# Splitting the first expert's weights inside the front, and reordering two stages there

## The chip, the cores and the metric

The kernel runs on one core of one Trainium2 chip. The metric is the device time of one execution in microseconds (us). The engines are TensorE (PE, matmuls), VectorE (DVE), ScalarE (ACT), GpSimd (POOL) and SyncE (SP, which only issues DMAs); the text uses either name.

## What is computed

A transformer layer on 16 batches of 512 tokens of width 256: a linear attention and a mixture of 8 experts with two choices per token.

```python
h = layernorm(x) * (1 + ca) + sa
q, k, v = split(h @ Wqkv + bqkv);  q /= |q|;  k /= |k|
x = x + ga * ((q * sum_over_tokens(k * v)) @ Wout + bout)
h = layernorm(x) * (1 + cb) + sb
scores = softmax(h @ router_w);  weights, experts = top_k(scores, 2)
# per choice k and expert e: the first 1024 tokens that chose e
y = gelu(h[tokens] @ w1[e]) @ w2[e]                 # 256 -> 1024 -> 256
out = x + gb * (sum_k y_k * weight_k + bias)
```

## The kernel before

It has two parts, one after the other, and each engine's instructions are written out in order by hand. Engines wait on semaphores only.

**The front** (`attend_and_route`) goes through the 16 batches. A function `pipeline` walks rounds n = -3 to 17, and in each round calls each engine's stages in the order of a list; a stage with offset `off` works on batch m = n + off. All matmul operands are split into a high part in a rounded format (`_hi`, written by ScalarE or VectorE) and the rest (`_lo`, by VectorE), and three products replace one. The stages that matter here, by the names in the lists:

- PE: `q_lengths` (16 one-column matmuls into `ps_s`, L672), `ranks` (counts of tokens ahead, L714 to L719), `output` (24 matmuls into `ps_qo`, L685 to L687), `kv_sums` (L662), `x1_turn` (transposes, L696), `q_product` (L646 to L648), `route` (router logits, L704).
- DVE: `ranks_out` to `rows_out` (eight small instructions, L1032 to L1067, that give each token's row in the experts' input), `share_sums`, `first_weight`, `second_weight` (the choices' weights, L1017 to L1025, written into the tile `h2`), `scaled` (`h2c`, L968) and `shifted` (`h2`, L961), which make the experts' input rows, and `attended` (`x1`, L921), which waits for `output`. After `shifted` of a batch the semaphore `h2_ready` counts up.
- ACT: `norm2(0..3)` (`xn2`, L454), `norm1` (`xn`, L436), `x1_turned` (L518), `q_parts` (L526, L530).
- POOL: per batch `bias_added` and `x_gated` (DMAs), `labelled` (token numbers into `h2`), and `scatter`: eight indirect DMAs (L381), four for first choices (k = 0) and then four for second ones (k = 1), that write the rows of `h2` to `expert_in` in DRAM. `scatter(m)` waits for `h2_ready` of batch m.
- SP: loads and stores per batch (`ahead`), and, after round 11, the loads of the first expert's `w1_raw` and `w2_raw` (1 MB each).

**The experts** (`experts`) work through 32 blocks m of 512 rows, four blocks per expert: blocks 0 and 1 of an expert hold first choices, 2 and 3 second ones. At its start every engine waits for the front's last semaphores (`front_over`). SP loads block 0 once all k = 0 scatters have landed (`rows_landed`), then block 1, then the next expert's `w1_raw` and `w2_raw` (each once the part before has been split), then block 2. PE: `turn_x(m)` (8 transposes into `ps_x`, L1262), then for each of four pairs q `hidden(m, q)` (12 matmuls, L1276 to L1278) and `result(m - 1, q)` (24 matmuls, L1290 to L1292); `turn_x(m + 1)` stands behind `hidden(m, 0)`. At the first block of an expert PE waits for `w1_lo`, at the second for `w2_lo`:

```python
            if m % PER == 1:
                pe.wait_ge(w2lo_ready, m // PER + 1)
```

ACT: `gelu(m, q)` (L1233 and the high part L1237), `x_hi(m + 1)` behind pair 1 (L1218), `w1_top`, `w2_top` (L1223, L1228). DVE: `g_rest` (L1332), `x_lo` (L1314), `w1_rest`, `w2_rest` (L1319, L1324), results and sums. The front's tiles are given back before the second part, whose tiles take the same memory; `w1_raw` and `w2_raw` live throughout.

## Time and profile before

| what | value |
|---|---|
| median of 3 runs | 1169.64 us (1169.14 to 1172.21) |
| the profiled execution | 1170.49 us, of which its span is 1168.7 us |
| front, until the last `h2` | 0 to 382.8 us |
| no matmul, between the parts | 378.3 to 399.1 us |
| experts | 399.1 us to the end |
| TensorE busy over the span | 1101.6 us (94%) |
| mean granted TensorE clock | 0.97 |

The times of rows are microseconds from the span's start. A row of a timeline reads: start, duration, engine, line, operation, output<-inputs, count, and in brackets how long the engine had been idle before it and which instruction released it.

### The profile page before, as it was taken

The numbers are of one execution on the slowest core, as the hardware profiler recorded it, in microseconds if no ns is written. First come the engines' busy times: TensorE is split into PE (matmuls) and PEld (weight loads), VectorE is DVE, ScalarE is ACT, GpSimd is POOL, SyncE is SP. The second block draws the span as 40 slices with busy tenths as digits, with TensorE's granted clock in tenths as the row PEclk, the third lists the DMA queues.
The fourth block names the chain that finished last, engine by engine and source line by source line (L and its number), as shares of the span: only waits on it lengthen the run. The fifth ranks groups of instructions, "written<-read, shape, count | busy, mean of one in ns | idle before, by whom it ended". The sixth has DMA issues, their size and how long they took to land.

```text
span 1168.7 us, 19266 instructions
## 1 busy us (share of the span) xinstructions
PE 1101.6 (94%) x7158; PEld 982.5 (84%) x7158; DVE 614.9 (53%) x1519; ACT 558.0 (48%) x901; POOL 623.4 (53%) x661
## 2 busy tenths in 40 slices
PE   6897999999996299999999999999999999999995
PEld 4786888888886289999999999999999999999995
DVE  7476888888876245334434434434434543444332
ACT  4575767676753264345334434434444434443430
POOL 1023545354555732747557557575574664755744
PEclk9998999999996599999999999999999999999998
DMA  8995675766855623324323422432432432322311
GB/s 310 330 307 150 156 202 151 180 178 154 256 138 134 213 69 125 101 85 133 120 78 107 154 86 90 166 105 72 152 117 77 142 110 89 104 79 78 102 56 69
DMA packets 55581, 161.53 MB, mean 138 GB/s; under 512 B 11317, under 2 KB 19976, under 8 KB 53440
## 3 DMA queue, kind: packets, MB, share of 16 engines
q0 software_dynamic: 29184, 83.40, 26.1%
q1 hardware_dynamic: 26304, 76.91, 18.8%
q8 instruction: 57, 0.93, 0.3%
q14 instruction: 36, 0.29, 0.1%
HBM read 101.61 MB, written 67.83 MB: 145 GB/s over the span
## 4 chain that ended last, share of the span: by engine, by line
PE 86%; DVE 8%; DMA 2%; issue 2%; ACT 1%; POOL 0%; SPq 0%; DVEq 0%; POOLq 0%
PE ps_y L1290 10%; PE ps_y L1292 10%; PE ps_y L1291 10%; PE ps_h L1276 10%; PE ps_h L1278 10%; PE ps_h L1277 10%; PE ps_s L672 3%; PE ps_x L1262 2%; PE ps_s L704 2%; DVE x L921 2%; PE ps_kv L629 2%; DMA xt<-in_L_attn_x 2%; PE ps_kv L630 2%; PE ps_qo L685 2%; PE ps_kv L631 1%
## 5 line engine op out<-in xcount | busy, mean ns | idle before, releaser
L1332 DVE TENSOR_TENSOR g_lo<-g,g_hi 128x1024 fp32r<-128x1024 f32 x128 | 156.9, 1226 | 412.4 <-ACT g_hi L1237 412.4
L1233 ACT ACTIVATE g<-ps_h 128x1024 f32<-128x1024 f32 x128 | 131.5, 1027 | 415.0 <-PE ps_h L1278 415.0
L1290 PE MATMUL ps_y<-w_hi,g_hi 128*128 128x256 f32 x1024 | 291.6, 285 | 0.7 <-issue 0.7
L1292 PE MATMUL ps_y<-w_hi,g_lo 128*128 128x256 f32 x1024 | 288.5, 282 | 0.0
L1291 PE MATMUL ps_y<-w_lo,g_hi 128*128 128x256 f32 x1024 | 287.9, 281 | 0.0
L1187 POOL DMA_INDIRECT out_dram<-y,ids x128 | 136.6, 1067 | 208.7 <-DVE y L1350 174.8
L381 POOL DMA_INDIRECT expert_in<-h,row x128 | 135.5, 1059 | 170.0 <-DVE h L961 94.1
L1276 PE MATMUL ps_h<-xT_hi,w_hi 128*128 128x512 f32 x512 | 203.3, 397 | 2.5 <-DVE xT_lo L1314 2.5
L1278 PE MATMUL ps_h<-xT_hi,w_lo 128*128 128x512 f32 x512 | 202.9, 396 | 0.0
L1277 PE MATMUL ps_h<-xT_lo,w_hi 128*128 128x512 f32 x512 | 202.4, 395 | 0.0
L1290 PEld LDWEIGHTS ps_y<-w_hi,g_hi 128*128 128x128 f32 x1024 | 192.9, 188 | 4.9 <-issue 0.8
L1291 PEld LDWEIGHTS ps_y<-w_lo,g_hi 128*128 128x128 f32 x1024 | 193.1, 189 | 4.3
L1292 PEld LDWEIGHTS ps_y<-w_hi,g_lo 128*128 128x128 f32 x1024 | 192.6, 188 | 0.0
L1180 POOL DMA_INDIRECT so_far<-out_dram,ids x128 | 146.4, 1144 | 63.3 <-issue 36.7
L1172 POOL DMA_INDIRECT gb<-gates_dram,ids x128 | 154.6, 1208 | 38.5 <-issue 33.8
L1237 ACT ACTIVATE g_hi<-g 128x1024 fp32r<-128x1024 f32 x128 | 135.7, 1060 | 4.1
L1278 PEld LDWEIGHTS ps_h<-xT_hi,w_lo 128*128 128x128 f32 x512 | 96.9, 189 | 22.8
L1276 PEld LDWEIGHTS ps_h<-xT_hi,w_hi 128*128 128x128 f32 x512 | 96.9, 189 | 19.9 <-issue 2.8
L1277 PEld LDWEIGHTS ps_h<-xT_lo,w_hi 128*128 128x128 f32 x512 | 97.3, 190 | 17.2
L1343 DVE SCALAR_TENSOR_TENSOR y<-ps_y,share,gb 128x256 f32<-128x256 f32 x128 | 61.3, 479 | 16.0 <-PE ps_y L1292 16.0
L629 PE MATMUL ps_kv<-wqkv_hi,hT_hi 128*128 128x512 f32 x128 | 56.0, 437 | 13.7 <-DVE kv L875 13.5
L1262 PE MATMUL ps_x<-ident,xin 128*128 128x128 f32 x256 | 34.0, 277 | 20.8 <-DMA xin<-expert_in 20.8
(174 smaller groups left out, 1684.7 us busy)
## 6 DMA issues: line engine op xcount, KB each, us to landing
expert_in<-zeros SPq DMA_DIRECT2D x16, 1040.0 KB, 15.6
xin<-expert_in SPq DMA_DIRECT2D x32, 520.0 KB, 3.7
w_raw<-in_L_ffn_w SPq DMA_DIRECT2D x16, 1024.0 KB, 6.3
xt<-in_L_attn_x SPq DMA_DIRECT2D x16, 512.0 KB, 6.2
xt<-gates_dram POOLq DMA_DIRECT2D x16, 512.0 KB, 9.6
out_dram<-x SPq DMA_DIRECT2D x16, 512.0 KB, 5.2
out_dram<-gates_dram POOLq DMA_DIRECT2D x16, 512.0 KB, 7.5
gates<-gates_dram SPq DMA_DIRECT2D x16, 384.0 KB, 6.5
```

Of the source, the lines that this page charges most:

```text
L381: pool.indirect_dma_start(out=expert_in, out_offset=bass.IndirectOffsetOnAxis(ap=at, axis=0), in_=h2[:, par, j], in_offset=None, bounds_ch ...
L1172: pool.indirect_dma_start(out=gb[:, m % 2, j], out_offset=None, in_=gates_dram, in_offset=index(m, j, SEL)).then_inc(gb_in[m % 2], 16)
L1180: pool.indirect_dma_start(out=so_far[:, m % 2, j], out_offset=None, in_=out_flat, in_offset=index(m, j, TOK), bounds_check=B * T - 1, oob_ ...
L1187: pool.indirect_dma_start(out=out_flat, out_offset=index(m, j, TOK), in_=y[:, m % 2, j], in_offset=None, bounds_check=B * T - 1, oob_is_er ...
L1237: act.activation(g_hi[:, m % 2, 2 * q:2 * q + 2], g[:, q % 2], ACT.Copy).then_inc(ghi_ready, 1)
L1276: pe.matmul(to, w1_hi[:, w, c, fs], xT_hi[:, par, c], start=(c == 0), stop=False)
L1277: pe.matmul(to, w1_hi[:, w, c, fs], xT_lo[:, par, c], start=False, stop=False)
L1278: last = pe.matmul(to, w1_lo[:, w, c, fs], xT_hi[:, par, c], start=False, stop=(c == C - 1))
L1290: pe.matmul(to, g_hi[:, par, f, rows], w2_hi[:, w, f], start=(f == 0), stop=False)
L1291: pe.matmul(to, g_hi[:, par, f, rows], w2_lo[:, w, f], start=False, stop=False)
L1292: last = pe.matmul(to, g_lo[:, par, f, rows], w2_hi[:, w, f], start=False, stop=(f == FC - 1))
L1332: dve.tensor_tensor(g_lo[:, m % 2, 2 * q:2 * q + 2], g[:, q % 2], g_hi[:, m % 2, 2 * q:2 * q + 2].bitcast(F32), ALU.subtract).then_inc(glo ...
```

## The change

1. The first expert's `w1` is split in the front: tiles `w1_first_hi` and `w1_first_lo` live throughout and take the place of one of the two buffers in the experts. ACT makes the high part in two halves in round 12 (`first_top`, behind `norm1`), and DVE the rest, one half in round 12 and one in round 13 (`first_rest`, ahead of `attended`). SP's loads of the two weights move from behind round 11 to behind round 7.
2. The first expert's `w2` is split inside the first block: `w2_top(0)` behind `gelu(0, 2)`, `w2_rest(0)` behind `g_rest(0, 2)`.
3. On DVE `scaled` and the three weight stages go ahead of `ranks_out`; for batches 14 and 15 `shifted` goes right behind `rows_out` instead of behind `norm2_mean` of the next batch.
4. On PE `router_sums_of` and `q_lengths` go ahead of `ranks`.
5. SP issues block 1's load only when block 0's has landed.
6. The tiles `h2` and `row` are allocated earlier.

```diff
@@ attend_and_route, sync
-        for n in range(B - 4):
+        for n in range(B // 2):
             ahead(n)
         sp.dma_start(w1_raw[:, :, :], w1[0]...).then_inc(first_w_in, 16)
         sp.dma_start(w2_raw[:, :, :], w2[0]...).then_inc(first_w_in, 16)
-        for n in range(B - 4, B):
+        for n in range(B // 2, B):
             ahead(n)
@@ attend_and_route, scalar
+        def first_top(m, i, par):
+            if m == B - 4:
+                act.wait_ge(first_w_in, 32)
+                act.activation(first_w.hi[:, 0], w1_raw[:, 0], ACT.Copy).then_inc(first_w.hi_half, 1)
+                act.activation(first_w.hi[:, 1], w1_raw[:, 1], ACT.Copy).then_inc(first_w.hi_ready, 1)
-                       (second_modulated, 1), (share_parts, -1), (q_length, 0), (norm1, 3), (x1_turned, 0),
+                       (second_modulated, 1), (share_parts, -1), (q_length, 0), (norm1, 3), (first_top, 0), (x1_turned, 0),
@@ attend_and_route, tensor
-        pipeline(pe, [(x_turned, 2), (kv_tiles, 1), (second_turned, 1), (router_columns, 1), (ranks, -1),
-                      (router_sums_of, 0), (q_lengths, 0), (output, 0), (kv_sums, 1),
+        pipeline(pe, [(x_turned, 2), (kv_tiles, 1), (second_turned, 1), (router_columns, 1), (router_sums_of, 0), (q_lengths, 0),
+                      (ranks, -1), (output, 0), (kv_sums, 1),
@@ attend_and_route, vector
+        def early_shifted(m, i, par):
+            if m < B - 2:
+                shifted(m, i, par)
+        def last_shifted(m, i, par):
+            if m >= B - 2:
+                shifted(m, i, par)
+        def first_rest(m, i, par):
+            if m == B - 4:
+                dve.wait_ge(first_w.hi_half, 1)
+                dve.tensor_tensor(first_w.lo[:, 0], w1_raw[:, 0], first_w.hi[:, 0].bitcast(F32), ALU.subtract)
+            if m == B - 3:
+                dve.wait_ge(first_w.hi_ready, 1)
+                dve.tensor_tensor(first_w.lo[:, 1], w1_raw[:, 1], ...).then_inc(first_w.lo_ready, 1)
+                       (scaled, -1), (share_sums, -1), (first_weight, -1), (second_weight, -1),
                        (ranks_out, -1), (own_ranks, -1), (rank_sums, -1), (row_parts, -1),
-                       (row_sums, -1), (rows_out, -1), (share_sums, -1), (first_weight, -1), (second_weight, -1),
-                       (scaled, -1), (attended, 0), (norm2_stats, 0), (norm2_mean, 0), (shifted, -1),
+                       (row_sums, -1), (rows_out, -1), (last_shifted, -1), (first_rest, 0),
+                       (attended, 0), (norm2_stats, 0), (norm2_mean, 0), (early_shifted, -1),
@@ experts, sync
         front_over(sp)
         load_block(0)
+        sp.wait_ge(xin_in[0], 16)
         load_block(1)
         load_weights(1)
@@ experts, scalar
-        act.wait_ge(ends.first_w_in, 32)
         front_over(act)
-        w1_top(0)
-        w2_top(0)
         x_hi(0)
...
+                if q == 2 and m == 0:
+                    w2_top(0)
@@ experts, vector
         front_over(dve)
-        w1_rest(0)
-        w2_rest(0)
         x_lo(0)
...
+                if q == 2 and m == 0:
+                    w2_rest(0)
```

The order of the instructions changes on three engines. First VectorE in round 15, where it finishes the input rows of batch 14 and then takes `attended` of batch 15 (`x`); `h` is the tile `h2`, `h2c` the scaled rows, `total` and the two `h` of L1021 and L1025 the choices' weights. Before:

```order
L1067 SCALAR_TENSOR_TENSOR row<-row_f,choice_base 128x8 [waits scattered10,scattered00,rowf_ready]
L1017 TENSOR_REDUCE total<-shares 128x4 [waits shares_ready]
L1021 RECIPROCAL h<-total 128x4 [waits total_ready]
L1025 TENSOR_TENSOR h<-shares,h 128x4 [waits w0_ready]
L968 TENSOR_TENSOR h2c<-xn,gates 128x1024 [waits h2_ready,xn2_ready]
L921 SCALAR_TENSOR_TENSOR x<-ps_qo,rq,xt 128x256 [waits x1_out,xn2_ready,xg_in3,x1T_done,o_done,rq_ready]
L921 SCALAR_TENSOR_TENSOR x<-ps_qo,rq,xt 128x256 x3
L928 BN_STATS st<-x 128x6 [waits x1_ready]
L928 BN_STATS st<-x 128x6 x3
L935 BN_AGGR mv<-st 128x2 [waits nmr2_ready,st2_ready]
L935 BN_AGGR mv<-st 128x2 x3
L961 TENSOR_TENSOR h<-h2c,gates 128x4x256 [waits scattered10,scattered00,h2c_ready]
```

The same place in the change, from the weights to the shift:

```order
L1044 TENSOR_REDUCE total<-shares 128x4 [waits shares_ready]
L1051 RECIPROCAL h<-total 128x4 [waits scattered10,scattered00,total_ready]
L1055 TENSOR_TENSOR h<-shares,h 128x4 [waits w0_ready]
L1062 TENSOR_TENSOR rank_all<-ps_m,seen 128x64 [waits seen_ready,own_ready,rank_done]
L1068 TENSOR_TENSOR seen<-ps_m,seen 128x16 [waits rankall_ready]
L1070 TENSOR_TENSOR rank_own<-rank_all,onehot 128x64 [waits rank_ready]
L1076 TENSOR_REDUCE rank<-rank_own 128x8 [waits own_ready]
L1082 SCALAR_TENSOR_TENSOR over<-rank,far 128x8 [waits rank_ready]
L1083 SCALAR_TENSOR_TENSOR row_in<-chosen,rank 128x8
L1089 TENSOR_TENSOR row_f<-over,row_in 128x8 [waits row_ready,rowin_ready]
L1097 SCALAR_TENSOR_TENSOR row<-row_f,choice_base 128x8 [waits scattered10,scattered00,rowf_ready]
L980 TENSOR_TENSOR h<-h2c,gates 128x4x256 [waits scattered10,scattered00,h2c_ready]
```

The scaling now stands ahead of these rows, and the shift (`h` of L980) comes ahead of `attended`, which was ahead of it.

Second, ScalarE where the experts begin; `g` and `g_hi` are the two halves of a `gelu`, two rows for each pair q. Before:

```order
L1223 ACTIVATE w_hi<-w_raw 128x2048 [waits h2_ready,shares_ready,x1_out,rank_done,first_w_in]
L1228 ACTIVATE w_hi<-w_raw 128x2048
L1218 ACTIVATE xT_hi<-ps_x 128x1024 [waits xT_done]
L1233 ACT_TABLE_LOAD
L1233 ACTIVATE g<-ps_h 128x1024 [waits h_done]
L1237 ACTIVATE g_hi<-g 128x1024 [waits g_ready]
```

The change, from block 0's rows on:

```order
L1260 ACTIVATE xT_hi<-ps_x 128x1024 [waits x1_out,h2_ready,xT_done,shares_ready,rank_done]
L1275 ACT_TABLE_LOAD
L1275 ACTIVATE g<-ps_h 128x1024 [waits h_done]
L1279 ACTIVATE g_hi<-g 128x1024 [waits g_ready]
L1275 ACTIVATE g<-ps_h 128x1024 [waits h_done]
L1279 ACTIVATE g_hi<-g 128x1024 [waits g_ready]
L1260 ACTIVATE xT_hi<-ps_x 128x1024 [waits xT_done]
L1275 ACTIVATE g<-ps_h 128x1024 [waits glo_ready,h_done]
L1279 ACTIVATE g_hi<-g 128x1024 [waits g_ready]
L1270 ACTIVATE w_hi<-w_raw 128x2048
L1275 ACTIVATE g<-ps_h 128x1024 [waits glo_ready,h_done]
```

Both splits leave the head of the part, and that of `w2` (L1270) now stands between pairs 2 and 3 of block 0.

Third, SyncE's issues in the change: blocks 0 and 1, the second expert's two weights, block 2.

```order
L1187 DMA xin<-expert_in 128x1040 [waits x1_out,h2_ready,scattered00,shares_ready,scattered01,rank_done]
L1187 DMA xin<-expert_in 128x1040 [waits xin_in0]
L1178 DMA w_raw<-in_L_ffn_w 128x2x1024 [waits w1lo_ready]
L1180 DMA w_raw<-in_L_ffn_w 128x8x256 [waits w2lo_ready]
L1187 DMA xin<-expert_in 128x1040 [waits xT_done,meta_ready,scattered11,scattered10]
```

The order is that of before; the wait for `xin_in0` is new, and block 2's load stands behind the wait for `w2lo_ready`, as before, but that semaphore now counts up inside block 0.

## Rows read from the trace of the kernel before

**Rows 1.** The page's slices of the span: granted TensorE clock in tenths

```profile
PEclk9998999999996599999999999999999999999998
```

**Rows 2.** Chain that ended last, around the parts' border: start, duration, what

```profile
392.31 2.36 DMA expert_in<-h,row
394.74 4.23 DMA xin<-expert_in
```

**Rows 3.** GpSimd's timeline: scatter of batches 13 (last issue), 14 and 15

```profile
364.83 0.98 POOL L381 DMA_INDIRECT expert_in<-h,row  x1 [0.30 <-issue]
373.52 1.07 POOL L381 DMA_INDIRECT expert_in<-h,row  x1 [6.53 <-issue]
...
385.61 2.97 POOL L381 DMA_INDIRECT expert_in<-h,row  x1 [0.78 <-POOL h L409]
388.89 1.84 POOL L381 DMA_INDIRECT expert_in<-h,row  x1 [0.31 <-issue]
```

**Rows 4.** VectorE's timeline, rounds 15 and 16 and the experts' start

```profile
359.21 1.40 DVE L884 SCALAR_TENSOR_TENSOR q_lo<-ps_qo,bq_cols,q_hi 128x512 fp32r<-128x512 f32 x2
...
368.06 1.66 DVE L921 SCALAR_TENSOR_TENSOR x<-ps_qo,rq,xt 128x256 f32<-128x256 f32 x4 [4.39 <-PE ps_qo L687]
...
371.49 1.19 DVE L961 TENSOR_TENSOR h<-h2c,gates 128x1024 f32<-128x1024 f32 x1
...
378.35 0.23 DVE L1032 TENSOR_TENSOR rank_all<-ps_m,seen 128x64 f32<-128x64 f32 x1 [0.68 <-PE ps_m L719]
...
381.54 1.23 DVE L961 TENSOR_TENSOR h<-h2c,gates 128x1024 f32<-128x1024 f32 x1
...
387.56 2.29 DVE L1324 TENSOR_TENSOR w_lo<-w_raw,w_hi 128x2048 fp32r<-128x2048 f32 x1
```

**Rows 5.** TensorE's timeline: an early pause, round 15, and block 0

```profile
25.38 0.50 PE L629 MATMUL ps_kv<-wqkv_hi,hT_hi 128*128 128x512 f32 x1 [3.35 <-DVE kv L875]
...
359.18 3.55 PE L672 MATMUL ps_s<-ones_f,q_sq 128*128 128x1 f32 x16
...
403.51 0.77 PE L1276 MATMUL ps_h<-xT_hi,w_hi 128*128 128x512 f32 x1 [2.46 <-DVE xT_lo L1314]
...
418.00 0.40 PE L1276 MATMUL ps_h<-xT_hi,w_hi 128*128 128x512 f32 x1
...
420.80 1.03 PE L1262 MATMUL ps_x<-ident,xin 128*128 128x128 f32 x8
```

**Rows 6.** ScalarE's timeline: round 12, round 15, the experts' start, block 0

```profile
306.31 0.59 ACT L454 ACTIVATE xn<-x,neg_mr,rs 128x256 f32<-128x256 f32 x1
...
307.88 2.06 ACT L436 ACTIVATE xn<-xt,neg_mr,rs 128x256 f32<-128x256 f32 x4
...
356.09 1.27 ACT L530 ACTIVATE q_sq<-ps_qo,bq_cols 128x512 f32<-128x512 f32 x2
...
384.77 1.89 ACT L1228 ACTIVATE w_hi<-w_raw 128x2048 fp32r<-128x2048 f32 x1
...
416.57 1.06 ACT L1237 ACTIVATE g_hi<-g 128x1024 fp32r<-128x1024 f32 x1
```

**Rows 7.** VectorE's timeline: `kv_tile(3)` and `attended` of round 12, `attended` of 13

```profile
305.90 0.42 DVE L875 TENSOR_TENSOR kv<-ps_kv,k_sb 128x256 f32<-128x256 f32 x1 [0.69 <-ACT k_sb L484]
...
310.56 1.66 DVE L921 SCALAR_TENSOR_TENSOR x<-ps_qo,rq,xt 128x256 f32<-128x256 f32 x4 [1.18 <-PE ps_qo L687]
...
330.30 1.66 DVE L921 SCALAR_TENSOR_TENSOR x<-ps_qo,rq,xt 128x256 f32<-128x256 f32 x4 [1.08 <-PE ps_qo L687]
```

**Rows 8.** Tile `xin` at 385 to 450: its loads, issue to landing

```profile
DMA to landing us min/median/max: 4.0/4.7/7.3
```

**Rows 9.** Tile `w_raw` at 385 to 480: its loads, issue to landing

```profile
DMA to landing us min/median/max: 5.3/7.3/10.9
```

**Rows 10.** Stretches of time: PE busy and count, granted clock, DMA share, GB/s

```profile
26.00:28.00 2.00, 2.00 (x7) 0.59 0.26 36
...
408.00:409.00 1.00, 1.00 (x6) 0.67 1.00 332
```

More of the change, by code:

```diff
@@ L62, in adaln_moe_kernel @@
         w2_raw = sb("w2_raw", [P, FC, D])
+        w1_first_hi = sb("w1_first_hi", [P, C, F], F32R)
+        w1_first_lo = sb("w1_first_lo", [P, C, F], F32R)
+        first_w = FirstWeights(w1_first_hi, w1_first_lo, sem("w1hi_half"), sem("w1hi_ready"), sem("w1lo_ready"))
         sb, ps = memory(first)
         front, done = attend_and_route(nc, sb, ps, sem, x_rows, Wqkv, bqkv, Wout, bout, router_w, ffn_bias, cond,
-                                       wmod, gates_dram, out_rows, expert_in, ident, w1, w2, w1_raw, w2_raw)
+                                       wmod, gates_dram, out_rows, expert_in, ident, w1, w2, w1_raw, w2_raw,
+                                       first_w)
         first.close()
         sb, ps = memory(second)
-        back = experts(nc, sb, ps, sem, w1, w2, w1_raw, w2_raw, in_blocks, ident, gates_dram, out_flat, done)
+        back = experts(nc, sb, ps, sem, w1, w2, w1_raw, w2_raw, in_blocks, ident, gates_dram, out_flat, done, first_w)
         with nc.Block() as block:
@@ L107 @@
 @dataclass
+class FirstWeights:
+    hi: object
+    lo: object
+    hi_half: object
+    hi_ready: object
+    lo_ready: object
+@dataclass
 class Ends:
@@ L118, in attend_and_route @@
 def attend_and_route(nc, sb, ps, sem, x_rows, Wqkv, bqkv, Wout, bout, router_w, ffn_bias, cond, wmod,
-                     gates_dram, out_rows, expert_in, ident, w1, w2, w1_raw, w2_raw):
+                     gates_dram, out_rows, expert_in, ident, w1, w2, w1_raw, w2_raw, first_w):
     ZROWS, XDEEP, GDEEP = 8, 4, 4
@@ L171, in attend_and_route @@
     q_hi = sb("q_hi", [P, C, T], F32R)
+    h2 = sb("h2", [P, 2, J, RW])
+    row = sb("row", [P, 2, J * K], U32)
     q_lo = sb("q_lo", [P, C, T], F32R)
@@ L179, in attend_and_route @@
     x1 = sb("x1", [P, J, D])
-    h2 = sb("h2", [P, 2, J, RW])
-    row = sb("row", [P, 2, J * K], U32)
     st2 = sb("st2", [P, J, 6])
@@ L1020, in first_weight @@
             dve.wait_ge(s["total_ready"], m + 1)
+            if m > 1:
+                for k in range(K):
+                    dve.wait_ge(scattered[k][par], 16 * J * i)
             dve.reciprocal(h2[:, par, :, D + W0], total[:, :]).then_inc(s["w0_ready"], 1)
@@ L1069, in rows_out @@
                                      ALU.min, ALU.add).then_inc(s["row_ready"], 1)
+        def first_rest(m, i, par):
[4 more added lines that the diff above has]
+                dve.wait_ge(first_w.hi_ready, 1)
+                dve.tensor_tensor(first_w.lo[:, 1], w1_raw[:, 1], first_w.hi[:, 1].bitcast(F32),
+                                  ALU.subtract).then_inc(first_w.lo_ready, 1)
         pipeline(dve, [(logits_out, -1), (best, -1), (best_no, -1), (chosen_out, -1), (marks, -1), (gated_rest, 0),
@@ L1081, in attend_and_route, with experts @@
     return Engines(sync, gpsimd, scalar, tensor, vector), ends
-def experts(nc, sb, ps, sem, w1, w2, w1_raw, w2_raw, in_blocks, ident, gates_dram, out_flat, ends):
+def experts(nc, sb, ps, sem, w1, w2, w1_raw, w2_raw, in_blocks, ident, gates_dram, out_flat, ends, first_w):
     DEEP = 4
-    w1_hi = sb("w1_hi", [P, 2, C, F], F32R)
-    w1_lo = sb("w1_lo", [P, 2, C, F], F32R)
+    w1_hi = [first_w.hi, sb("w1_second_hi", [P, C, F], F32R)]
+    w1_lo = [first_w.lo, sb("w1_second_lo", [P, C, F], F32R)]
     w2_hi = sb("w2_hi", [P, 2, FC, D], F32R)
@@ L1107, in experts @@
     w1_in, w2_in = sem("w1_in"), sem("w2_in")
-    w1hi_ready, w1lo_ready, w2hi_ready, w2lo_ready = map(sem, "w1hi_ready w1lo_ready w2hi_ready w2lo_ready".split())
+    w1hi_ready, w1lo_ready = first_w.hi_ready, first_w.lo_ready
+    w2hi_ready, w2lo_ready = sem("w2hi_ready"), sem("w2lo_ready")
     xin_in = [sem("xin_in0"), sem("xin_in1")]
@@ L1222, in w1_top @@
             after(act, h_done, PAIRS * PER * (e - 1))
-            act.activation(w1_hi[:, e % 2], w1_raw[:, :, :], ACT.Copy).then_inc(w1hi_ready, 1)
+            act.activation(w1_hi[e % 2][:, :, :], w1_raw[:, :, :], ACT.Copy).then_inc(w1hi_ready, 1)
         def w2_top(e):
@@ L1275, in hidden @@
                 for c in range(C):
-                    pe.matmul(to, w1_hi[:, w, c, fs], xT_hi[:, par, c], start=(c == 0), stop=False)
-                    pe.matmul(to, w1_hi[:, w, c, fs], xT_lo[:, par, c], start=False, stop=False)
-                    last = pe.matmul(to, w1_lo[:, w, c, fs], xT_hi[:, par, c], start=False, stop=(c == C - 1))
+                    pe.matmul(to, w1_hi[w][:, c, fs], xT_hi[:, par, c], start=(c == 0), stop=False)
+                    pe.matmul(to, w1_hi[w][:, c, fs], xT_lo[:, par, c], start=False, stop=False)
+                    last = pe.matmul(to, w1_lo[w][:, c, fs], xT_hi[:, par, c], start=False, stop=(c == C - 1))
             last.then_inc(h_done, 1)
@@ L1318, in w1_rest @@
             dve.wait_ge(w1hi_ready, e + 1)
-            dve.tensor_tensor(w1_lo[:, e % 2], w1_raw[:, :, :], w1_hi[:, e % 2].bitcast(F32),
+            dve.tensor_tensor(w1_lo[e % 2][:, :, :], w1_raw[:, :, :], w1_hi[e % 2][:, :, :].bitcast(F32),
                               ALU.subtract).then_inc(w1lo_ready, 1)
```

## The prediction

> **What bounds the kernel now.** I read the page first: TensorE is busy 94% of the span, and the slices of its granted clock fall below full speed in one place for long, between 350 and 410 us [rows 1]. So the kernel has three stretches: a front in rounds of about 20 us (`attended` of rounds 12 and 13 is 19.7 apart [rows 7]), an expert part in which TensorE never stops, and a gap of 20.8 us without a matmul between them. Then the chain around the gap: it runs over GpSimd's last scatters, the landing of the fourth (2.36 us), and block 0's load (4.23 us) [rows 2]. The experts start when GpSimd has issued four indirect DMAs of batch 15, and what happens in the gap on other engines matters only through that. Third, the timelines of the engines ahead of it: GpSimd is idle before batch 14's scatter for 6.53 us, and batch 15's begins at 385.61 [rows 3], although its input rows were complete at 382.8 [rows 4]: GpSimd was still busy with batch 14.
>
> **The change, part by part.** A minus is time gained at the moment block 0 has landed; a plus is lost there or in block 0.
>
> *The last batch, TensorE.* In round 15 `q_lengths` began at 359.18 and took 3.55, behind `ranks`, which waited for DVE [rows 5]. The squares it needs were complete at 357.4 [rows 6]. Ahead of `ranks` it ends at about 360.9, `ranks` takes 0.5, and `output` starts at 361.4 instead of 362.7 (it also needs `q_lo`, complete at 360.6 [rows 4]). The clock was low here and I leave it low: with it high, `output` would start at 360.7 and run in half the time, bounded by DVE's arrival at `attended` (365.0: `q_lo` at 360.6, 3.2 for ranks, weights and scaling, as from 378.35 to 381.54, and 1.2 for the shift [rows 4]). So `attended` moves from 368.06 to between 365.0 and 366.8; I take 366.5: **-1.5** (-1.3 to -3.0).
>
> *The last batch, DVE.* `rank_all` waited 0.68 for TensorE and the scaling came later [rows 4]; now the scaling fills that wait: **-0.6**.
>
> *GpSimd free earlier.* Batch 14's shift ran at 371.49 to 372.7, behind `attended` [rows 4], and its scatter started at 373.52 [rows 3]. Now it comes ahead of `attended`, complete at 365.0. GpSimd has issued batch 13 at 365.8 [rows 3] ; from one batch's first issue to the next's is 12.1 (373.52 to 385.61), of which eight issues of 0.98 with 0.30 between them take 10.2, so its small work takes 1.9. Batch 14 starts at 367.7, and GpSimd is ready at 379.8. Batch 15's rows are complete at 382.8 - 1.5 - 0.6 = 380.7, and a scatter starts 0.85 after (372.7 to 373.52). That is 381.5, whereas before it started 2.8 after its rows: **-2.0**.
>
> *No weight split beside the scatter.* The first two issues of batch 15 took 2.97 and 1.84, where others take 1.07 and 0.98 [rows 3]. Two splits of 2.29 each ran on DVE at that time, the second from 387.56 to 389.85 [rows 4]. Without them the issues go at their usual pace: **-2.7** (0 to -2.8). The Trainium skill (SBUF — State Buffer, "Who interferes with whom") states that a vector instruction with two inputs in SBUF contends with a GpSimd instruction that reads SBUF, but also that `tensor_tensor` had been seen not to stall a DMA's descriptor generation. By the second statement the long issues would have another cause and this term would be 0. The rows speak for the first, since the issue's end follows the splits' end within 0.9 us.
>
> *Block 0's load alone.* Its 4.23 [rows 2] shared the queue with three more loads; the shortest of four was 4.0 [rows 8]. I take **-0.4** (0 to -0.7).
>
> Together -7.2: block 0 would have landed at 391.8 instead of 399.0.
>
> *The split of w1 in the rounds.* ACT's two halves (1.06 each, from a high part of the same size) end at 307.88 + 2.06 + 2.12 = 312.1 [rows 6], before `x1` is complete and can be turned (310.56 + 1.66 [rows 7]); they cost nothing. DVE is not as free. In round 12 the first half is complete at 307.88 + 2.06 + 1.06 = 311.0 [rows 6], DVE subtracts for 1.2 (an instruction of 128x1024 took 1.19 to 1.23 [rows 4]) and reaches `attended` at 312.1 instead of 310.56 [rows 7]: +1.5. In round 13 DVE had 1.08 of slack at `attended` [rows 7]. Moving `scaled` up costs it 0.6 of that in every round: it comes behind `kv_tile(3)`, which ended at 306.3 [rows 7], and needs `xn2`, complete at 306.9 [rows 6]. The other half takes 1.2, so +0.7. TensorE waits for `attended` in both: **+2.2** (+1.0 to +2.4). In rounds without a half the 0.6 fits into slack of 1.18 and costs nothing; with the slack gone it would cost 0.6 times 14, or 8 us. The DMAs of the weights come four rounds earlier, and the next load of `x` stands ahead of them on SP's queue: nothing.
>
> *w2 in block 0.* This is the part that I think decides. Relative to the old times: ACT ends pair 2 at 417.6, then splits `w2` for 1.89 to 419.5 [rows 6]; DVE subtracts for 2.29 to 421.8 [rows 4]. TensorE has finished pair 3 at 418.0 [rows 5] and the first matmul of block 1 waits for `w2_lo`: it starts at 421.9, **+3.9**. Behind that wait stand all matmuls of block 1.
>
> *Block 2's load.* SP waits for the same semaphore ahead of the second expert's `w2` and of block 2, so both are issued at 421.9 and 422.4. Block 2 comes behind 1 MB on the same queue. Loads of rows took 4.0 to 7.3, the longer one behind others [rows 8]; a weight load took 5.3 to 10.9 [rows 9]. I take 5.9 from its own issue, 428.3 (426.4 to 429.7). `turn_x(2)` stood at 420.80 [rows 5] and would now be at 428.4, in all +7.6: **+3.7** more (+1.8 to +5.0) on top of the first wait. The Trainium skill (DMA: Bandwidth & Descriptors, "Queues, rings and completion order") says that each DMA engine takes a queue's descriptors in ring order, which speaks for the upper half: block 2 behind the whole weight.
>
> *The clock.* After a pause of 3.35 at the start of the front [rows 5] the granted clock fell to half within 26 to 28 us [rows 10]. A pause of 3.9 in block 0 is longer, so the clock falls. What runs slow before 428.4 is hidden by the wait for block 2; behind it, a low stretch like that of block 0's start (403.5 to 408.7, 5.2 us [rows 5, 10]) costs half its length, 2.6, or nothing if the clock is back. I take **+1.7**.
>
> **The sum.** -7.2 + 2.2 + 3.9 + 3.7 + 1.7 = +4.3. On the profiled execution (1170.49, its span 1168.7) that is 1174.8; it stands 0.85 above the median of the runs, so I forecast **1174.0**, slower by 0.4%. From this kernel's measurement 0.3%, 3.5 us, can be told from no change.
>
> **Rivals.**
>
> *Block 2 is in time.* If its rows land before TensorE has done pair 0 of block 1 at half clock (427.1), the second wait nearly goes: +0.5 instead of 3.7 and no low clock behind. 1174.0 - 3.2 - 1.7 = **1169.1**, no change. For it: one row load landed after 4.0. Against: 1 MB ahead of it. Chance 0.18.
>
> *The split is covered.* If `w2_lo` is complete before TensorE ends pair 3, which requires ACT to reach it 3.9 us sooner or TensorE to be that much slower in block 0, neither wait arises and the clock stays: 1174.0 - 9.3 = **1164.7**, faster by 0.4%. For it: ACT has nothing to do while TensorE runs pair 0 for 5.2 us. Against: the order puts the split behind pair 2, and that idle time comes before. It decides at 418.0. Chance 0.14, in which I include a larger gain in the gap.
>
> *The clock falls in round 12 too.* `kv_sums`, a wait of 1.7 and the transposes lie between two dense stretches. If the clock falls there, a low stretch of 3 to 7 us costs half: **1177.5**. For it: the early pause. Against: 1.7 is shorter than 3.35. Chance 0.14.
>
> *GpSimd's long issues have another cause.* Then 2.7 are missing: **1176.7**. Chance 0.08. By the skill's second statement above this would be the outcome.
>
> The forecast itself has 0.46; its own range is 1171.5 to 1176.5. The range for 8 in 10 is 1165.5 to 1179. Faster by over 0.3%: 0.14. Within: 0.18 from the first rival and 0.11 of the forecast's own lower part, 0.29. Slower: 0.57.
>
> **What would show it.** The steps are right if the next profile has: `attended` of round 12 about 1.5 later relative to `output`; batch 15's first scatter of about 1.1 us, near 383.7 (381.5 + 2.2); block 0 landed near 394; in block 0 an idle TensorE for about 3.9 us that is released by DVE's `w_lo`, then one of 1 to 4 us at `ps_x` released by the DMA of `xin`. They are wrong if TensorE enters block 1 without a pause, or if the undisturbed rounds of the front become longer.

## The result and the profile after

The changed kernel takes 1178.46 us (median of 12 runs, 1171.75 to 1182.46), the kernel before in the same session 1170.91 (12 runs, 1169.0 to 1174.47). The ratio is 1.0057, 95% interval 1.0038 to 1.0077: slower by 0.6%, or 4.4 to 9.0 us. The forecast was 1174.0 (1165.5 to 1179). The profiled execution took 1175.08, its span 1173.4, and lies in the lower part of its runs, which matters below.

The page's slices of the granted clock, after; where [rows 1] has 6, 5 and 9 tenths at its low place, there are now 7, 6 and 8. The 8 is the slice from 411 to 440 us, with a new low stretch in block 0:

```profile
PEclk9998999999997689999999999999999999999998
```

I cut both executions at the same four marks: `attended` of each batch, the first `ps_x` of the experts, the third (`turn_x(2)`), and the end of the span.

| stretch | before | after | difference |
|---|---|---|---|
| start to `attended` of batch 11 | 289.94 | 291.56 | +1.6 |
| batch 11 to 12 (the first half on DVE) | 20.62 | 21.79 | +1.2 |
| batch 12 to 13 (the second half) | 19.74 | 21.95 | +2.2 |
| batch 13 to 14 | 19.00 | 18.91 | -0.1 |
| batch 14 to 15 | 18.76 | 16.48 | -2.3 |
| batch 15 to the first `ps_x` | 31.05 | 25.49 | -5.6 |
| first to third `ps_x` | 21.69 | 29.24 | +7.6 |
| from there to the end | 747.9 | 748.0 | +0.1 |

The first line is not the change's: in batch 3 `attended` already stands 2.0 later, and over the profiles of all kernels here it stood anywhere from 120.4 to 128.2. The rest sums to +3.1. In the line of the first to the third `ps_x` the second one comes 0.9 sooner than before (8.76 after the first, at 404.95, instead of 9.62): the clock, low since the gap, was back 7.5 us after the first `ps_x` and not 9.6. That is not the change's either: its second profile, below, takes 9.84.

VectorE's timeline after, for [rows 4] and [rows 7]: start, duration, instruction, and in brackets idle time and releaser.

```profile
312.22 1.23 DVE L1104 TENSOR_TENSOR w_first_lo<-w_raw,w_first_hi 128x1024 fp32r<-128x1024 f32 x1 [0.48 <-ACT w_first_hi L549]
313.36 1.65 DVE L940 SCALAR_TENSOR_TENSOR x<-ps_qo,rq,xt 128x256 f32<-128x256 f32 x4
...
334.18 1.22 DVE L1107 TENSOR_TENSOR w_first_lo<-w_raw,w_first_hi 128x1024 fp32r<-128x1024 f32 x1
335.31 1.65 DVE L940 SCALAR_TENSOR_TENSOR x<-ps_qo,rq,xt 128x256 f32<-128x256 f32 x4
...
354.22 1.66 DVE L940 SCALAR_TENSOR_TENSOR x<-ps_qo,rq,xt 128x256 f32<-128x256 f32 x4 [0.19 <-PE ps_qo L706]
...
370.70 1.66 DVE L940 SCALAR_TENSOR_TENSOR x<-ps_qo,rq,xt 128x256 f32<-128x256 f32 x4 [0.90 <-PE ps_qo L706]
...
383.75 1.23 DVE L980 TENSOR_TENSOR h<-h2c,gates 128x1024 f32<-128x1024 f32 x1
...
415.67 2.29 DVE L1365 TENSOR_TENSOR w_lo<-w_raw,w_hi 128x2048 fp32r<-128x2048 f32 x1 [0.58 <-ACT w_hi L1270]
```

In batches 12 and 13 `attended` has no bracket: DVE arrives last, straight from the half of `w1`, where before it had 1.18 and 1.08 to spare. In batch 14 0.19 is left. The split of `w2` ends at 417.96.

TensorE's timeline after, for [rows 5]:

```profile
315.07 1.97 PE L715 MATMUL ps_T<-ident,x 128*128 128x128 f32 x8 [1.43 <-DVE x L940]
...
362.34 3.27 PE L691 MATMUL ps_s<-ones_f,q_sq 128*128 128x1 f32 x16 [0.82 <-ACT q_sq L543]
...
418.02 0.80 PE L1317 MATMUL ps_h<-xT_hi,w_first_hi 128*128 128x512 f32 x1 [3.67 <-DVE w_lo L1365]
...
425.43 1.09 PE L1303 MATMUL ps_x<-ident,xin 128*128 128x128 f32 x8 [1.92 <-DMA xin<-expert_in]
```

The two new waits of block 0 stand here, 3.67 and 1.92. The eight transposes of round 12 take 1.97, those at 425.43 only 1.09. The granted clock in stretches of 2 us says why (busy TensorE and count, clock, DMA share, GB/s), for [rows 10]:

```profile
314.00:316.00 2.00, 0.93 (x5) 0.73 1.05 213
316.00:318.00 2.00, 2.00 (x8) 0.50 0.86 317
...
420.00:422.00 2.00, 2.00 (x6) 0.50 0.99 323
...
424.00:426.00 2.00, 0.57 (x5) 0.97 1.02 414
```

In round 12 the clock fell to its lower level, 1.2 GHz, which it did nowhere in the rounds around there before. After the wait for `w2_lo` it was low too, but back when TensorE waited for block 2's rows. In the kernel before, the transposes of round 12 stand 0.14 behind the one-column matmuls, where they now wait 1.43:

```profile
310.30 1.84 PE L662 MATMUL ps_m<-rk,kv 128*128 128x1 f32 x16
312.28 1.09 PE L696 MATMUL ps_T<-ident,x 128*128 128x128 f32 x8
```

GpSimd's timeline, for [rows 3], and the chain that ended last, for [rows 2]:

```profile
372.61 1.07 POOL L394 DMA_INDIRECT expert_in<-h,row  x1 [0.78 <-POOL h L422]
...
385.81 1.07 POOL L394 DMA_INDIRECT expert_in<-h,row  x1 [1.94 <-DVE h L980]
387.18 1.01 POOL L394 DMA_INDIRECT expert_in<-h,row  x1 [0.31 <-issue]
```

```profile
389.77 2.35 DMA expert_in<-h,row
392.20 3.85 DMA xin<-expert_in
...
418.54 6.85 DMA xin<-expert_in
```

Batch 15's scatter now waits for its rows (`h`), no longer for GpSimd's own work, and its issues take 1.07 and 1.01 instead of 2.97 and 1.84. The chain has a second load of rows, block 2's, of 6.85.

### The profile page after: what moved, and what is told of

It reads as the page before. It is cut to its first block, busy times and chain, and to the rows that moved or that the text cites. A ratio compares the mean times of both kernels' runs of the same rounds, so it can differ in the third digit from the quotient of the medians.

```text
span 1173.4 us, 19282 instructions
## 1 busy us (share of the span) xinstructions
PE 1105.0 (94%) x7158; PEld 987.0 (84%) x7158; DVE 616.9 (53%) x1520; ACT 555.8 (47%) x902; POOL 621.8 (53%) x661
## 4 chain that ended last, share of the span: by engine, by line
PE 83%; DVE 8%; DMA 3%; issue 3%; ACT 2%; POOL 0%; SPq 0%; DVEq 0%; POOLq 0%; ACTq 0%
PE ps_y L1331 10%; PE ps_y L1333 10%; PE ps_y L1332 10%; PE ps_h L1317 10%; PE ps_h L1319 10%; PE ps_h L1318 10%; PE ps_x L1303 2%; DVE x L940 2%; PE ps_s L723 2%; PE ps_kv L648 2%; PE ps_s L691 2%; DMA xt<-in_L_attn_x 2%; PE ps_kv L649 2%; PE ps_kv L650 2%; PE ps_T L715 2%
## 5 line engine op out<-in xcount | busy, mean ns | idle before, releaser
L394 POOL DMA_INDIRECT expert_in<-h,row x128 | 132.4, 1035 | 168.9 <-DVE h L980 106.1
L1317 PE MATMUL ps_h<-xT_hi,w_first_hi 128*128 128x512 f32 x256 | 103.0, 402 | 6.3 <-DVE w_lo L1365 3.7
L1319 PE MATMUL ps_h<-xT_hi,w_first_lo 128*128 128x512 f32 x256 | 102.5, 401 | 0.0
L1318 PE MATMUL ps_h<-xT_lo,w_first_hi 128*128 128x512 f32 x256 | 102.2, 399 | 0.0
L1317 PE MATMUL ps_h<-xT_hi,w_second_hi 128*128 128x512 f32 x256 | 101.1, 395 | 0.0
L1319 PE MATMUL ps_h<-xT_hi,w_second_lo 128*128 128x512 f32 x256 | 101.0, 395 | 0.0
L1318 PE MATMUL ps_h<-xT_lo,w_second_hi 128*128 128x512 f32 x256 | 100.7, 394 | 0.0
L1317 PEld LDWEIGHTS ps_h<-xT_hi,w_first_hi 128*128 128x128 f32 x256 | 49.1, 192 | 15.8 <-DVE w_lo L1365 4.1
```

The source lines that it names most:

```text
L394: pool.indirect_dma_start(out=expert_in, out_offset=bass.IndirectOffsetOnAxis(ap=at, axis=0), in_=h2[:, par, j], in_offset=None, bounds_ch ...
L1317: pe.matmul(to, w1_hi[w][:, c, fs], xT_hi[:, par, c], start=(c == 0), stop=False)
L1318: pe.matmul(to, w1_hi[w][:, c, fs], xT_lo[:, par, c], start=False, stop=False)
L1319: last = pe.matmul(to, w1_lo[w][:, c, fs], xT_hi[:, par, c], start=False, stop=(c == C - 1))
```

## Experiments

The first four kernels and the runs of before beside them shared one chip (before: 1172.5), the next four a second (1172.43), the last two a third (1171.68). Ratios are to the kernel before on the same chip.

### The change once more

> The changed kernel itself, a second time, beside the three others. Its twelve runs spread over 10.7 us and the kernel before's over 5.5, with a mean granted clock of 0.963 to 0.970. Theory 1 (the clock falls in the front's rounds 12 and 13 in some executions for long, in others for short): ratio near 1.006 (1177 to 1179), and the profile differs from the first one only in how long the clock is low near 312 to 340 us. Theory 2 (the spread comes from block 0 and 1, where TensorE pauses twice): the profile's front is as long as before's and the difference lies behind 396 us.

Measured: 1175.31 (12 runs, 1170.81 to 1182.42), ratio 1.0028 (1.0004 to 1.0053). The profiled execution (1175.61) shows what a single profile had left out. Its windows, and `turn_x(2)`:

```profile
314.00:316.00 2.00, 2.00 (x6) 0.50 0.50 165
...
334.00:336.00 2.00, 2.00 (x9) 0.50 1.03 329
```

```profile
424.65 1.42 PE L1303 MATMUL ps_x<-ident,xin 128*128 128x128 f32 x8 [2.60 <-DMA xin<-expert_in]
```

The clock fell in round 12 and again in round 13, and from `attended` of batch 13 to that of 14 it takes 20.52 instead of 18.91. The wait there is the same in both profiles, and the clock is not; these are the transposes of round 13, in the first profile and in this one:

```profile
337.02 1.09 PE L715 MATMUL ps_T<-ident,x 128*128 128x128 f32 x8 [0.84 <-DVE x L940]
333.21 1.97 PE L715 MATMUL ps_T<-ident,x 128*128 128x128 f32 x8 [0.83 <-DVE x L940]
```

Of the four profiles with the halves in these places (these two and the next two kernels) three have this second fall and a length of 20.38 to 20.52. So one fall of the clock in a round costs 1.5 to 1.6. It also fell behind the wait for block 2: from the first `ps_x` to the end it takes 779.78, 10.2 over before, where the first profile had 7.6. Of the 2.6 between them, 1.3 stand ahead of the third `ps_x`, most of them at the start of block 0, and 1.3 behind it. Both theories hold in part: these two executions of one kernel differ by 1.6 in the rounds and 2.6 in the experts. The runs spread over 11.6 us.

### Block 2's load ahead of the second expert's w2

```diff
-        load_weights(1)
+        after(sp, w1lo_ready, 1)
+        sp.dma_start(w1_raw..., w1[1]...)
+        load_block(2)
+        after(sp, w2lo_ready, 1)
+        sp.dma_start(w2_raw..., w2[1]...)
```

> The change, with block 2's load issued ahead of the wait for w2_lo. If block 2's rows were late because SyncE stood at that wait (my theory), the wait at the transposes of block 2 goes, and the time falls by what it cost beyond the slow clock: 1.9 us in the profile and up to 3.7 where the clock was high. So 1174.5 to 1176.6 against 1178.5 for the change. The rival, that the load waits for batch 15's last scatters and not for SyncE's order: no difference.

Measured: 1171.73 (12 runs), ratio 0.9993 (0.9977 to 1.0009). TensorE's timeline in block 0:

```profile
418.76 0.50 PE L1322 MATMUL ps_h<-xT_hi,w_first_hi 128*128 128x512 f32 x1 [3.68 <-DVE w_lo L1370]
...
423.21 1.03 PE L1308 MATMUL ps_x<-ident,xin 128*128 128x128 f32 x8
```

The wait for `w2_lo` is as in the change, that for the rows is gone; first `ps_x` to the end is 775.39, +5.8 over before. That is 2.1 more than the wait: the granted clock was 0.50 from 420 to 423 us behind it, and no second wait hides that now. Block 2's place on SP's queue is worth 3.6 us of the medians (1175.31 to 1171.73), and 1.8 or 4.4 against the two profiles of the change.

### w2 split while TensorE runs pair 0

```diff
         x_hi(0)
+        w2_top(0)
...
-                if q == 2 and m == 0:
-                    w2_top(0)
```

and the same for `w2_rest(0)` behind `x_lo(0)` on DVE.

> The change, with the split of w2 moved ahead of pair 0's gelu: ScalarE behind x_hi(0), VectorE behind x_lo(0), where both stand idle while TensorE runs pair 0. My theory: both waits of TensorE in block 0 and 1 go, 7.5 us, so 1171 (a ratio of 0.9936 to the change, about 1.000 to before). The rival, that the splits only move a wait to another place of block 0 (the table load and gelu come later): 3 to 4 us at most, 1175.

Measured: 1167.95 (12 runs, 1164.8 to 1176.3), ratio 0.9972 (0.9949 to 0.9995). Neither of the two waits is left; `turn_x(2)` has no bracket:

```profile
421.19 1.04 PE L1302 MATMUL ps_x<-ident,xin 128*128 128x128 f32 x8
```

First `ps_x` to the end is 770.25, within 0.7 of before. ACT splits at 401.83 and DVE at 403.76, when both would wait for pair 0. One moved line removes 7.4 us of the change: the two waits of block 0 had one cause.

### The order changes without any split in the front

```diff
-        def first_top(m, i, par): ...
-        def first_rest(m, i, par): ...
@@ experts, scalar (and vector likewise)
+        w1_top(0)
+        w2_top(0)
         x_hi(0)
```

The weight loads stand behind round 11 again; block 1's load is still held.

> The changed order in the front and the held-back load of block 1 alone: both first splits are made at the head of the experts, as before, and nothing of them in the rounds or in block 0. My sum: the earlier attended (2.0), the order on VectorE (0.5), GpSimd free (2.0), the load (0.4), and a part of the slow issues, since the first issue now comes before VectorE's splits; so 5 us faster than before, 1166. The rival, that the gap was shortened mainly because no split ran beside the scatter: 2 us faster or less.

Measured: 1164.48 (6 runs, 1163.02 to 1166.69), ratio 0.9934 (0.991 to 0.9958), faster than before by 0.7%. I had expected 1166. The stretches of its profile sum to -4.5 against before (the last round 17.97, -0.8; batch 15 to the first `ps_x` 28.17, -2.9; from there to the end 768.77, -0.8), while the medians differ by 8.0; where the rest comes from is open. The rounds are 20.51, 19.72 and 18.96 long, as before. The splits stand beside batch 15's scatter again, and here is what they do to it (VectorE's timeline, then GpSimd's):

```profile
384.95 2.30 DVE L1346 TENSOR_TENSOR w_first_lo<-w_raw,w_first_hi 128x2048 fp32r<-128x2048 f32 x1 [2.23 <-ACT w_first_hi L1250]
387.17 2.28 DVE L1351 TENSOR_TENSOR w_lo<-w_raw,w_hi 128x2048 fp32r<-128x2048 f32 x1
```

```profile
384.92 1.01 POOL L394 DMA_INDIRECT expert_in<-h,row  x1 [0.31 <-issue]
386.24 1.85 POOL L394 DMA_INDIRECT expert_in<-h,row  x1 [0.30 <-issue]
388.40 1.90 POOL L394 DMA_INDIRECT expert_in<-h,row  x1 [0.30 <-issue]
390.60 0.97 POOL L394 DMA_INDIRECT expert_in<-h,row  x1 [0.30 <-issue]
```

The scatter starts sooner relative to the splits than before, so the third and fourth issue are the long ones, by 0.9 each. Before, the first issue took 2.97, 1.9 over its usual 1.07, because it began 0.26 into the first split (385.35 to 387.64). ScalarE's own splits are not the cause, since the first two issues (383.55 and 384.92, 1.07 and 1.01 long) ran beside them:

```profile
382.91 1.91 ACT L1250 ACTIVATE w_first_hi<-w_raw 128x2048 fp32r<-128x2048 f32 x1 [5.55 <-DVE h L974]
384.72 1.89 ACT L1255 ACTIVATE w_hi<-w_raw 128x2048 fp32r<-128x2048 f32 x1
```

The two long ones began 1.29 and 1.23 into a split of VectorE's and end 0.84 and 0.85 behind its end; before, the two ended 0.94 and 0.88 behind theirs. The issue at 384.92, which began 0.03 ahead of a split, was not held up. So a long issue lasts until the split that it began in is over, and what a split costs depends on where in it an issue falls.

### w1 in quarters, behind the rounds' last work

```diff
-            if m == B - 4:
+            if B - 6 <= m < B - 2:
+                at = m - (B - 6)
+                c, fs = at // 2, slice(at % 2 * F // 2, (at % 2 + 1) * F // 2)
+                act.activation(first_w.hi[:, c, fs], w1_raw[:, c, fs], ACT.Copy)...
-                       (row_sums, -1), (rows_out, -1), (last_shifted, -1), (first_rest, 0),
+                       (row_sums, -1), (rows_out, -1), (last_shifted, -1),
-                       ... (gated_weights, 1)],
+                       ... (gated_weights, 1), (first_rest, 0)],
```

The same quarter goes through `tensor_tensor` on DVE.

> The change, with the first expert's w1 split in four quarters, one in each of rounds 10 to 13: ScalarE behind norm1 as in the change, VectorE at the end of its round, where it waits 1.1 us for the router logits. In the four profiles of kernels with the halves, attended of batches 12, 13 and 14 came 1.2, 2.2 and (in three of four) 1.4 us later than before. Theory 1: the first 0.7 to 1.2 of each is VectorE's work ahead of attended, the rest TensorE's low clock behind the longer pause; both go, so rounds of 20.5, 19.7 and 19.0 us, and 3.4 to 4.8 us less than the change (a ratio near 1.002 to 1.003 to before). The rival, that the longer rounds come from the splits' traffic or from GpSimd waiting beside them, wherever they stand: as slow as the change.

Measured: 1173.23 (12 runs), ratio 0.9997 (0.9979 to 1.0016). The rounds with a quarter are 20.50, 20.50, 19.72 and 18.93 long: the quarters cost nothing. By the ratios it is 3.6 to 7 us faster than the change, where I had expected 3.4 to 4.8. Block 0 keeps both waits, since `w2` and block 2 are where the change has them:

```profile
413.10 0.55 PE L1323 MATMUL ps_h<-xT_hi,w_first_hi 128*128 128x512 f32 x1 [3.67 <-DVE w_lo L1371]
...
420.57 1.97 PE L1309 MATMUL ps_x<-ident,xin 128*128 128x128 f32 x8 [2.85 <-DMA xin<-expert_in]
```

These transposes take 1.97 at the lower clock, and first `ps_x` to the end is 779.41, +9.8. From `attended` of batch 14 to that of 15 it took 18.77 in this execution, not 16.48, which took back much of the 3.4 gained before; the last experiment shows why.

### The version with all three: quarters, w2 early, block 2 ahead

> Quarters as in the run spread, w2 split early as in w2_early, block 2's load ahead of the wait as in block2_first. By the measured parts: from attended of batch 15 to block 0's first matmul 25.6 us (31.05 before), experts as long as before, rounds as before. That is order_only less 2.5 for the splits beside the scatter, so 1162 to 1163, a ratio of 0.992. The rival, that the parts share one cause (TensorE's clock) and don't add up: 1165 or more.

Measured: 1161.80 (6 runs, 1158.51 to 1165.15), ratio 0.9893 (0.9867 to 0.9919): faster than the kernel before by 1.1% (by the two medians 0.9%), and by the two ratios than the change by 1.3 to 1.6%. First `ps_x` to the end is 769.53, batch 15 to the first `ps_x` 25.20, and neither wait for `w2_lo` or for rows is left in block 0. The next four undo one part each of this version.

### One split of 2.29 beside the scatter

`w2_top(0)` ahead of `x_hi(0)`, `w2_rest(0)` ahead of `x_lo(0)`.

> The run best, with the split of w2 back at the head of the experts on both engines, so that VectorE's 2.3 us of subtracting two SBUF tiles runs beside batch 15's scatter. Theory 1 (the subtraction holds up GpSimd's indirect DMAs): one or two of the first four issues take 1.8 to 2.9 us instead of 0.98, block 0 starts 1.0 to 1.5 us later after attended of batch 15, 26.6 to 27.1 instead of 25.6. The rival (the long issues come from something else, such as the DMA of the biases just ahead): 25.6 as in best, all issues at 1.0.

Measured: 1163.56 (8 runs), ratio 0.9930 (0.9903 to 0.9957). GpSimd's timeline, third and fourth issue of batch 15:

```profile
382.18 1.85 POOL L394 DMA_INDIRECT expert_in<-h,row  x1 [0.30 <-issue]
384.34 0.97 POOL L394 DMA_INDIRECT expert_in<-h,row  x1 [0.31 <-issue]
```

One split, one long issue, +0.9; batch 15 to the first `ps_x` is 26.10 instead of 25.20, the same 0.9. From there to the end it takes 768.77, 0.8 less, but that is not the split's doing: the two kernels that follow hold it in block 0 and take 768.64 and 768.72. What differs is when the clock comes back at the start of block 0 (second `ps_x` 8.87 behind the first here, 9.49 in the version above, 8.74 and 8.81 in those two). So by the profiles the place of `w2` alone costs the 0.9, and the medians (+1.8) differ by less than their spread.

### The shift of batches 14 and 15 at its old place

```diff
-                       (row_sums, -1), (rows_out, -1), (last_shifted, -1),
+                       (row_sums, -1), (rows_out, -1),
```

> The run best, with the shift of batches 14 and 15 back behind norm2_mean of the next round, as before the change. My theory: batch 14's scatter starts 6 us later and GpSimd is still busy when batch 15's rows are complete, so 2.0 us between rows and issue come back: 1.5 to 2.5 us slower than best. The rival, that GpSimd's 1.9 us of small work and not batch 14 kept it busy: no difference.

Measured: 1164.36 (8 runs), ratio 0.9935 (0.9909 to 0.9960). Batch 15's first issue, here and then in the version above:

```profile
381.94 1.07 POOL L394 DMA_INDIRECT expert_in<-h,row  x1 [0.78 <-POOL h L422]
```

```profile
383.28 1.07 POOL L394 DMA_INDIRECT expert_in<-h,row  x1 [4.02 <-DVE h L982]
```

Without the shift GpSimd's own work releases the scatter, 4.08 after its rows were complete (377.86); with it the rows do. That is 3.3 here, against the 2.0 that I predicted from before; the medians differ by 2.6. The rows themselves came 2.3 sooner in this execution (the round before took 16.47, in the version above 18.78, the clock being low there), so counted from `attended` of batch 14 the first issue is only 1.4 later (34.86 instead of 33.49).

### Block 1's load not held

```diff
-        sp.wait_ge(xin_in[0], 16)
```

> The run best without the wait for block 0's rows ahead of block 1's load. My term for it was 0.4 (0 to 0.7): block 0's load takes 4.2 instead of 3.85 us, and the time differs by less than can be told (0.998 to 1.002 of best). The rival, that a block 1 loaded 4 us earlier relieves something behind it (the order of the queue ahead of block 2): the experts get shorter than 769.5 us and the kernel is no slower or faster than best.

Measured: 1163.81 (6 runs), ratio 0.9936 (0.9916 to 0.9956). Block 0's load in the chain, here and then in the version above:

```profile
383.54 4.81 DMA xin<-expert_in
```

```profile
389.68 3.95 DMA xin<-expert_in
```

0.86 longer; the step had 0.4, up to 0.7. From the first `ps_x` to the end it takes 768.72 instead of 769.53, which the rival had said, but the two kernels ahead of this one have the same length with the wait in place. I had expected the time within 0.2% of the version above; the ratios differ by 0.4%.

### Ranks ahead of the query lengths

```diff
-                      ... (router_sums_of, 0), (q_lengths, 0), (ranks, -1), (output, 0),
+                      ... (ranks, -1), (router_sums_of, 0), (q_lengths, 0), (output, 0),
```

> The run best with TensorE's ranks again ahead of q_lengths. In round 15 TensorE then waits for VectorE's onehot before q_lengths: attended of batch 15 comes 1.3 to 2.3 us later (theory: 18.8 us after that of batch 14 with the clock high ahead of it, and more than the 16.5 to 18.0 seen so far), the rest as in best, so 1163 to 1164. The rival: GpSimd, ready 1 us before batch 15's rows, would not gain from an earlier attended anyway, so no difference.

Measured: 1165.49 (6 runs), ratio 0.9941 (0.9922 to 0.9960). The rounds are 20.61, 19.82 and 19.02 long, the numbers of before within 0.1, against 20.51, 19.73 and 18.92: the order is worth 0.1 in every round. The last one is 18.86, where I had expected 2 more than in the version above, which has 18.78. Three timelines of TensorE resolve it, this kernel's, that of the kernel with one split (same order as the change), and that of the version above:

```profile
354.41 1.09 PE L717 MATMUL ps_T<-ident,x 128*128 128x128 f32 x8
...
362.14 0.28 PE L735 MATMUL ps_m<-onehot,ones_b 128*128 128x16 bf16 x4 [2.16 <-DVE onehot L1038]
362.58 3.55 PE L693 MATMUL ps_s<-ones_f,q_sq 128*128 128x1 f32 x16
```

```profile
349.31 1.09 PE L717 MATMUL ps_T<-ident,x 128*128 128x128 f32 x8
...
355.71 1.95 PE L693 MATMUL ps_s<-ones_f,q_sq 128*128 128x1 f32 x16 [0.83 <-ACT q_sq L543]
```

```profile
351.51 1.92 PE L717 MATMUL ps_T<-ident,x 128*128 128x128 f32 x8
...
359.50 1.95 PE L693 MATMUL ps_s<-ones_f,q_sq 128*128 128x1 f32 x16 [0.83 <-ACT q_sq L543]
```

From the start of the transposes to that of `q_lengths` it is 8.17 with ranks first, 6.40 with the change's order, and 7.99 in the version above, whose transposes already ran at the lower clock. So the order is worth 1.8 at `q_lengths`, and a fall of the clock one stage earlier takes 1.6 of it back. In the seven profiles with the change's order and full clock at those transposes and behind them the last round is 16.47 to 17.14, in the three where the clock fell there (twice during the transposes, once right behind them) 17.97 to 18.78, with ranks first 18.86.

The median was to be 1163 to 1164 and is 1165.49. All four kernels that undo one part have ratios 0.0037 to 0.0048 above that of the version with all three, 4 to 6 us, and no profile shows that much for its part (0.9, 1.4 to 3.3, 0.9, and 0.1 in each round). With six to eight runs each, the price of a single part is taken from the profiles here, and the six runs of the full version may be low ones.

## Why the prediction was right, and where it was not

**What bounded the kernel**: shown. The gap's end followed GpSimd and the fourth landing, and each part that reached it by that way reached the end of the span; from `turn_x(2)` on both kernels take the same time (747.9 and 748.0).

**The last batch, TensorE** (-1.5, -1.3 to -3.0): -2.3 in the profile and in its repetition. `q_lengths` began 8.12 after batch 14's `attended` instead of 9.88, as worked out, and undoing the order gives 18.86, before's length. Of the 2.3, 1.8 are the order and 0.6 the clock, which was back for the last seven matmuls of `output` (0.28 instead of 0.41 each); I had left it low. The gain of the order holds as long as the clock is full at the transposes ahead, which I had not named as a condition: with it low there the last round was 18.77 and 18.78, no gain at all.

**The last batch, DVE** (-0.6): from `attended` to the end of the rows' shift 14.71 before and 14.28 after, -0.4.

**GpSimd free earlier** (-2.0): the first issue followed the rows by 2.84 before, 0.83 after, -2.0. Undone alone, it costs 3.3 from the rows to the issue.

**No split beside the scatter** (-2.7): from the first issue to the fourth landing 9.06 before, 6.31 after, -2.75. That DVE's splits make the issues long was argued; the runs with two, one and no split beside it (two, one and no issue of 1.85 to 1.90) show it, and the first two issues beside ScalarE's splits rule those out. So the Trainium skill's first statement (SBUF — State Buffer, "Who interferes with whom"), that two inputs in SBUF contend with a GpSimd instruction that reads SBUF, agrees with these runs, if an indirect DMA's issue is taken as such an instruction (its row numbers lie in `row`). The outcome that I had drawn from the second, no loss, did not come: 0.9 us for a split of 2.29. Which part of the issue waits, no run shows.

**Block 0's load alone** (-0.4): 4.23 to 3.85; undone alone, 0.86.

Together these five are -7.8 against -7.2, 0.6 of it the clock in `output`.

**The split of w1 in the rounds** (+2.2, +1.0 to +2.4): this step was mis-sized. In the profile it is +1.2 and +2.2, in all 3.4, and in the repetition, which has another 1.5 in the round after, 4.95; both lie above its range. The DVE part was about right: +1.2 in round 12, where I had 1.5. What failed is the clock. I gave its fall in round 12 a chance of 0.14, because a pause of 1.7 is shorter than one of 3.35. In all four profiles with the halves in those places it fell there, around 1.84 of one-column matmuls, a pause of 1.42 to 1.43 and the transposes, and the rounds were 21.79 and 21.95 to 21.99 long; before and in the seven others they were 20.50 to 20.61 and 19.72 to 19.82. The price of a fall is 1.5 to 1.6, from round 13 with and without it, so about 1.5 of the 2.2 are the clock and the rest DVE's 0.7. No run holds the halves without a fall in round 12, so this division rests on round 13. The quarters, which leave `attended` where it was, cost nothing. The fall was also one of the rivals, but at 3.5 us on top: it came, at less than half that price.

**w2 in block 0** (+3.9): 3.67. The words on it held: the split stood behind pair 2, and ACT's idle time before it was no cover. Moved into that idle time, it cost nothing. That the low clock behind this wait hides in the next one is right too: without the next wait it costs 2.1.

**Block 2's load** (+3.7): first to third `ps_x` grew by 7.55, for 7.6 predicted in the two steps, but that near a hit is luck: the load took 6.85 from issue to landing instead of 5.9, and its issue came 0.9 sooner after the first `ps_x` (22.35 instead of 23.3), because block 0 began with the clock back sooner. With block 2 ahead of the weight the wait is gone, and so was the wait on the semaphore ahead of it: the early issue and the free queue are not told apart by that run, but 6.85 from issue to landing is the queue's part.

**The clock behind it** (+1.7): 0.1 in the first profile and 1.3 to 1.4 in two others (from the third `ps_x` to the end 748.0, then 749.25 and 749.23, before 747.9), where the clock fell once more behind the second wait. It is a term that comes or doesn't, and a little under 1.7 when it comes.

**The sum**: +4.3 predicted, +3.1 in the profiled execution, and 2.8 and 7.55 between the medians of two sessions. The sign and most terms were right. That the profile comes within 1.2 of the sum is in part luck: the halves cost 1.2 more, and 0.6 more gain in the gap and 1.6 less for the clock behind block 2 stand against it. The first session lies 4.5 above the forecast, and the halves' rounds account for 1.2 to 2.8 of it.

Open: why the clock falls after a pause of 0.83 in three executions and not after 0.85 in a fourth; why the ratio is 1.0057 in one session and 1.0028 in the other (their intervals overlap), and what moves the front's setup by up to 8 us between executions.

## What to carry to other kernels

Cover is a matter of place: the same 2.29 us of VectorE cost 0.9 beside a scatter, 3.7 and with the load behind it 7.6 at the end of block 0, and nothing while the engine would have waited for pair 0. When a semaphore starts to count later, list every issue that stands behind its wait in a queue, and move what doesn't need it ahead of it. Cut work for slack into pieces that leave the engine on time, because the delay of a stage beside one-column matmuls can cost the clock as well as the delay.

## What the runs showed of the hardware

- An indirect DMA's issue on GpSimd takes 0.97 to 1.07 alone and longer when it begins inside a VectorE subtraction of 128x2048 (2.29) with both inputs in SBUF: 2.97 when it began 0.26 into it, 1.84 to 1.90 at 1.23 to 1.33. All five such issues end 0.84 to 0.94 behind the subtraction. Beside ScalarE's copies of the same size issues take 1.01 to 1.07.
- The granted clock fell around 1.84 us of one-column matmuls and a pause of 1.42 to 1.43, much less than the 3.35 that I had taken as the sign; with 0.14 between the two, as before (310.30 + 1.84 to 312.28), it stayed. With 0.83 to 0.85 between them, a round later, it fell in three executions of four, and in the round of the next batch, with 0.13 to 0.20, in three of twelve. A fall cost 1.5 to 1.6 in the same round of the same kernel.
- A load of 0.5 MB of rows issued 0.5 us behind a 1 MB weight on the same queue landed 6.64 to 6.91 after its issue in three profiles; alone it took 3.85 to 3.95, and with the next block's issued right behind it 4.81, and 4.23 with that and two weights behind it.
- With one program on one chip, runs of the change differ by up to 11.6 us, those of the kernel before by about 9.
